# A new end of softmax attention with routing one pair sooner and 126 tiles, together with a new order of TensorE's groups in a pair

## The chip, the cores and the metric

One core of a Trainium2 chip runs the whole kernel as one program. Its engines are TensorE (PE, matmuls and transposes), VectorE (DVE), ScalarE (ACT), GpSimd (POOL) and SyncE (SP, which here only issues DMAs). Each engine works through its own list of instructions in order and waits on semaphores that the others raise. The metric is the device time of one execution in microseconds; lower is better.

## The reference, cut to what matters

An adaLN block on x of 8 batches, 512 rows and 128 columns in f32: a linear attention by features (16 heads), and then a second half that consists of softmax attention and a mixture of experts. This change lies mostly in the second half:

```python
xn = _rmsnorm(x, gamma1)                      # x: (8, 512, 128), 16 heads of 64
q = _rope(heads(xn @ q_w + q_b)); k = _rope(heads(xn @ k_w + k_b)); v = heads(xn @ v_w + v_b)
scores = jnp.where(causal, einsum('bhqd,bhkd->bhqk', q, k) / 8, -inf)
ctx = einsum('bhqk,bhkd->bhqd', softmax(scores), v)
attn_out = merge(ctx) @ o_w + o_b + xn
an = _rmsnorm(attn_out, gamma2)
shared = gelu(an @ sh_w1 + sh_b1) @ sh_w2 + sh_b2
aff = softmax(an @ router_w + router_b)       # 31 routed experts
topv, topi = top_k(aff, 3)                    # gates = the three largest
routed = sum over the 3 chosen experts of gate * (gelu(an @ re_w1 + re_b1) @ re_w2 + re_b2)
return shared + routed + an + attn_out
```

Both halves take a layer norm of x that is scaled and shifted by rows of a modulation (the adaLN part), and their results are gated and added to x.

## The kernel before, in words

**Setup and linear attention.** A loop `make_h` over the 8 batches norms x (four tiles of 128 rows each), then 64 steps do the linear attention, and a loop of four turns norms x again, two batches a turn (`normalise`, called from both loops; its work is DVE's). In the second loop POOL adds a bias row to 128x1024 elements beside it.

**Softmax attention.** 64 units, written out. A unit u is one batch and one **pair** of heads (8 pairs a batch). Each engine has its own written-out order for a unit, and the engines are staggered: in its unit u, PE computes the scores of pair u (`scores(u, t)` for the four blocks t of 128 queries), turns the probabilities into their transposes (`turn`), projects q and k two pairs ahead (`project_qk`), projects one tile of v four units ahead (`project_v(u + 4)`), multiplies the probabilities of the pair before with v (`context(u - 1)`), turns the inverse sums (`turn_inverse(u - 1)`) and multiplies one tile with the output weights (`output(u - 5)`). DVE takes each block's minimum (`minimum(u, t)`, both heads, scores are negated), rotates q and k of the next pair (`rotate`), copies the turned inverse (`save_inverse`) and v (`save_v`) out of bank 2, rounds q and k (`high_part`), scales the context (`scale_context`), and adds an output tile (`add_output`). ACT takes exponentials (`exp_p`), copies the turned probabilities (`save_pt`) and the projections (`save_raw`). POOL adds the rotated parts (`add_parts`) and makes the low parts (`low_part`). SP swaps the halves of q and k (`swap`, four DMAs each) and sends the inverse sums through DRAM (`spread_inverse`).

The waits that matter here:

```python
# PE, scores(u, t), t != 1:            pe.wait_ge(s_min, 8 * u + 2 * t)     # minimum of block t - 1 taken
# PE, scores(u, 1..3):                 pe.wait_ge(qk_lo, u * 2 + 2)         # POOL's low parts
# PE, project_v(c):                    pe.wait_ge(inv_saved, c - TB)        # save_inverse, same bank 2
# PE, context(u):                      pe.wait_ge(pT_ready, 4 * u + 4)
# DVE, save_v(c), half = c // TB:      if half >= 2: dve.wait_ge(c_done, (half - 1) * TB)
# DVE, minimum(u, t):                  dve.wait_ge(s_done, 8 * u + 2 * max(t, 1) + h + 1)
# DVE, rotate(which, u):               dve.wait_ge((q_swapped, k_swapped)[which], u * 64 + 64)
# ACT, save_raw(n, u):                 act.wait_ge((q_part, k_part)[n], u)
```

`v_sb` holds two groups of four v tiles, so `save_v(c)` must not overwrite a group before the contexts that read it are done: for c = u + 4 with u a multiple of 4 (u from 4 to 56, 14 units) it waits for `context(u - 1)`.

**Routing** of a batch is spread over the units of the next one by the `T_` constants (unit 8b + T): squares and their root on ACT (`t_squares`), `make_an`, the turn, logits, exponentials, `affinities`, `pick`, `choose`, `ranks` and `destinations`, and then POOL sends every row three times into `x_rows` by indirect DMAs (`send`, four DMAs for each of the three choices k, waiting for the choice before to have landed). What doesn't fit before unit 64 is done after the loop.

**Experts.** `tile_tables` works out which expert each tile of 128 sorted rows has; 32 steps of four tiles follow: SP fetches rows (`x_in`) and half of the weights, ACT the other half, PE turns, multiplies up and down, ACT applies the gelu, DVE scales (`scale_y`), POOL writes every tile out by an indirect DMA (`y_rows`). At last the three rows of each token are fetched, added, gated and stored.

## Time and profile before

| what | value |
|---|---|
| median of three runs | 1565.84 us (1554.7 to 1566.84) |
| profiled execution: time, span | 1560.98 us, 1559.2 us |
| busy over the span | PE 1206.0 us (77%), DVE 1100.0 us (71%), ACT 848.2 us (54%), POOL 888.2 us (57%) |
| 0 to 122 us: setup and `make_h` loop | PE 87 us busy, granted clock 0.69 to 0.75 |
| 122 to 440 us: linear attention | PE 273.16 us busy, clock 0.96 |
| 440 to 504 us: second norm | DVE 52.32 us, PE 7.86 us busy |
| 504 to 1260 us: softmax attention | PE 693.40 us, DVE 627.44 us, ACT 578.58 us busy, clock 0.99 |
| 1260 to 1275 us: last outputs | PE 10.66 us busy, clock 0.77 |
| 1275 to 1345 us: rest of routing | POOL 35.01 us, DVE 17.80 us busy, clock 0.52 |
| 1345 to 1362 us: start of the experts | PE 8.47 us busy |
| 1362 to 1527 us: experts | POOL 124.64 us busy and 128 gaps of 0.3 us between its DMAs |
| 1527 to 1559 us: gather and store | DVE 21.90 us busy |

The table shows which engine has least air in each stretch. An engine that is busy is not yet the one that sets the pace, so the stretches have to be read from the order of the instructions and from what each of them waited for.

### The profile page before, as it was taken

The numbers are of one execution on the slowest core, as the hardware profiler recorded it, in microseconds if no ns is written. First come the engines' busy times: TensorE is split into PE (matmuls) and PEld (weight loads), VectorE is DVE, ScalarE is ACT, GpSimd is POOL, SyncE is SP. The second block draws the span as 40 slices with busy tenths as digits, with TensorE's granted clock in tenths as the row PEclk, the third lists the DMA queues.
The fourth block names the chain that finished last, engine by engine and source line by source line (L and its number), as shares of the span: only waits on it lengthen the run. The fifth ranks groups of instructions, "written<-read, shape, count | busy, mean of one in ns | idle before, by whom it ended". The sixth has DMA issues, their size and how long they took to land.

```text
span 1559.2 us, 31448 instructions
## 1 busy us (share of the span) xinstructions
PE 1206.0 (77%) x10372; PEld 835.3 (54%) x10372; DVE 1100.0 (71%) x2962; ACT 848.2 (54%) x2096; POOL 888.2 (57%) x726
## 2 busy tenths in 40 slices
PE   5885989999921799999999999999998851288750
PEld 2343666666621456666666666666665541266650
DVE  7764777777767587788988888898988824044335
ACT  3443444454423477787877878787787721032220
POOL 0226877787522454454584765858575524377773
PEclk7676999999965799999999999999999975599885
DMA  9999950000100222222232322323222211387746
GB/s 335 409 409 408 327 63 2 2 2 3 42 1 0 54 70 74 71 72 72 67 94 67 86 77 70 89 71 88 76 78 69 69 35 51 78 240 210 204 125 224
DMA packets 144552, 178.65 MB, mean 115 GB/s; under 512 B 23664, under 2 KB 106640, under 8 KB 144272
## 3 DMA queue, kind: packets, MB, share of 16 engines
q1 hardware_dynamic: 128016, 153.50, 32.5%
q0 software_dynamic: 7168, 14.79, 2.7%
q10 hardware_dynamic: 9216, 8.43, 1.9%
q8 instruction: 84, 1.38, 0.4%
q14 instruction: 68, 0.56, 0.1%
HBM read 59.37 MB, written 87.91 MB: 94 GB/s over the span
## 4 chain that ended last, share of the span: by engine, by line
PE 25%; DVE 16%; issue 16%; POOL 15%; SPq 10%; DMA 10%; ACT 7%; DVEq 0%; ACTq 0%; POOLq 0%
PE bank L865 16%; SPq L417 7%; POOL y_rows L601 7%; DMA slab_k<-slab_k 3%; POOL x_rows L565 3%; PE pt_banks L865 3%; DMA inv_rows<-rinv_t 3%; PE pt_banks L1105 3%; SPq L429 2%; PE bank L934 2%; PE bank L991 1%; DVE q_hl L1525 1%; DMA mod_store<-inv_rows 1%; DMA x_rows<-t_rows,dest 1%; POOL k_hl L551 1%
## 5 line engine op out<-in xcount | busy, mean ns | idle before, releaser
L545 POOL TENSOR_TENSOR slab_k<-slab_q 128x512 f32<-128x512 f32 x128 | 184.9, 1457 | 250.4 <-DVE slab_q L1520 233.9
L748 ACT ACTIVATE slab_v<-pt_banks 128x256 f32<-128x256 f32 (+3 forms) x256 | 179.7, 702 | 123.7 <-PE pt_banks L1105 123.3
L743 ACT ACTIVATE slab_q<-slab_q,low 128x128 f32<-128x128 f32 (+2 forms) x384 | 219.3, 573 | 26.4 <-DVE low L1534 25.9
L1534 DVE CUSTOM_DVE_ANT_0 slab_q<-bank,const 128x128 f32<-128x128 f32 (+2 forms) x384 | 180.0, 504 | 34.2 <-PE bank L865 33.2
L1520 DVE TENSOR_TENSOR slab_q<-slab_k,rope 128x1024 f32<-128x1024 f32 x128 | 167.5, 1328 | 25.1 <-DMA slab_k<-slab_k 24.9
L1105 PE MATMUL pt_banks<-const,slab_q 128*128 128x128 f32 x1024 | 154.0, 283 | 25.2 <-ACT slab_v L748 25.0
L865 PE MATMUL bank<-k_hl,q_hl 64*128 64x256 f32 (+2 forms) x1152 | 152.3, 369 | 21.1 <-DVE low L1534 11.4
L601 POOL DMA_INDIRECT y_rows<-slab_v,slab_q x128 | 124.6, 974 | 56.7 <-issue 38.7
L865 PE MATMUL bank<-slab_v,mod_store 128*64 128x512 f32 (+3 forms) x1024 | 152.0, 439 | 5.8 <-issue 5.8
L1105 PEld LDWEIGHTS pt_banks<-const,slab_q 128*128 128x128 f32 x1024 | 108.6, 141 | 84.3 <-ACT slab_v L748 51.7
L509 POOL TENSOR_SCALAR work<-work,small 128x512 f32<-128x512 f32 x64 | 127.7, 1996 | 44.3 <-ACT work L665 40.9
L865 PE MATMUL bank<-x_hl,w_hl 128*128 128x512 f32 x384 | 123.2, 431 | 3.0 <-POOL x_hl L538 3.0
L865 PEld LDWEIGHTS bank<-k_hl,q_hl 64*128 64x128 f32 x1152 | 89.0, 186 | 61.8 <-issue 26.0
L565 POOL DMA_INDIRECT x_rows<-t_rows,dest x96 | 102.0, 1063 | 30.2 <-issue 22.0
L865 PEld LDWEIGHTS bank<-slab_v,mod_store 128*64 128x64 f32 x1024 | 69.7, 136 | 89.1 <-issue 77.7
L855 ACT ACTIVATE slab_k<-bank,w_in 128x128 f32<-128x128 f32 x128 | 36.6, 368 | 142.2 <-PE bank L865 141.3
L511 POOL TENSOR_SCALAR kf<-kf 128x512 f32<-128x512 f32 x64 | 95.2, 1487 | 19.7 <-ACT kf L665 15.4
L551 POOL TENSOR_TENSOR q_hl<-slab_k,q_hl 128x512 fp32r<-128x512 f32 x64 | 90.5, 1414 | 23.3 <-DVE q_hl L1525 23.3
L756 ACT ACTIVATE slab_k<-bank,cols 128x512 f32<-128x512 f32 x128 | 87.3, 682 | 26.9 <-DVE slab_q L1520 22.5
L1439 DVE TENSOR_TENSOR sq_qkn<-pt_banks,const 128x512 f32<-128x512 f32 x128 | 82.1, 682 | 17.2 <-PE pt_banks L865 17.2
L1754 DVE COPY slab_k<-bank 128x512 f32<-128x512 f32 x32 | 22.1, 690 | 99.9 <-PE bank L1259 97.5
L865 PE MATMUL pt_banks<-work,kf 64*128 64x128 f32 x1024 | 76.3, 290 | 9.1 <-POOL work L509 8.6
(279 smaller groups left out, 2677.3 us busy)
## 6 DMA issues: line engine op xcount, KB each, us to landing
x_rows<-slab_x SPq DMA_DIRECT2D x5, 13000.0 KB, 80.4
slab_k<-slab_k SPq DMA_DIRECT2D x512, 64.0 KB
mod_store<-inv_rows SPq DMA_DIRECT2D x128, 128.0 KB
slab_q<-x_rows SPq DMA_DIRECT2D x128, 65.0 KB
w_in<-w_rows ACTq DMA_DIRECT2D x64, 128.5 KB
w_in<-w_rows SPq DMA_DIRECT2D x64, 128.5 KB
w_rows<-in_w SPq DMA_DIRECT2D x2, 2048.0 KB, 56.2
picks<-y_rows SPq DMA_DIRECT2D x4, 768.0 KB, 4.8
```

The costliest lines, as they stand in the source:

```text
L417: sp.dma_start(raw[32 * k:32 * k + 32, 2 * which + 1, :], raw[32 * (k ^ 1):32 * (k ^ 1) + 32, 2 * which, :]).then_inc((q_swapped, k_swappe ...
L509: nc.gpsimd.tensor_scalar(qf[:, s % HALF, c], qf[:, s % HALF, c], EXP_LOW, wfeat, ALU.max, ALU.mult).then_inc(qw_ready, 1)
L545: nc.gpsimd.tensor_tensor((q_rot, k_rot)[which][:, u % 2, :], part[:, 2 * which, :], part[:, 2 * which + 1, :], ALU.add).then_inc((q_ready ...
L551: nc.gpsimd.tensor_tensor(hl[:, 1].bitcast(F32R), (q_rot, k_rot)[which][:, u % 2, :], hl[:, 0], ALU.subtract).then_inc(qk_lo, 1)
L565: nc.gpsimd.indirect_dma_start(x_rows, bass.IndirectOffsetOnAxis(dest[:, b % 2, at:at + 1], 0), t_rows[:, b % 2, t, :], None).then_inc(sen ...
L601: nc.gpsimd.indirect_dma_start(y_rows, bass.IndirectOffsetOnAxis(slot_id[:, r, t:t + 1].bitcast(U32), 0), y_sb[:, r, t, :], None).then_inc ...
L743: nc.scalar.activation(pr, pr, ACT.Exp, bias=low[:, t, h:h + 1], scale=-1.0, accum_out=rsum[:, u % 2, t, h:h + 1]).then_inc(p_exp, 1)
L748: nc.scalar.activation(pt[:, :, 0:t + 1, t * P:(t + 1) * P], pt_banks[:, :, 0:(t + 1) * P].rearrange("p h (k q) -> p h k q", q=P), ACT.Cop ...
L865: return nc.tensor.matmul(o, l, r, start=start, stop=stop, **kw)
L1105: m = nc.tensor.transpose(bank[5 + h][:, k * P:(k + 1) * P], prob[t][:, h, k * P:(k + 1) * P], ident)
L1520: v.tensor_tensor(part[:, k, :], raw[:, k, :], rope[:], ALU.mult).then_inc((q_part, k_part)[which], 1)
L1534: v.tensor_tensor_reduce(out=prob[t][:, h, :], in0=bank[3 + h][:, score_cols(t)], in1=mask_b[:, SEQ - n:SEQ], scale=1.0, scalar=3e38, op0= ...
```

## The change

- PE in unit u: `project_qk(1)` and `turn_inverse` now come before `turn(u - 1, 3)`, `project_v` right behind it, `output` before `turn(u, 1)`. ACT copies the q projection before `save_pt(u - 1, 3)`. DVE copies the inverse between the two rotations, and v before `minimum(u, 2)`.
- Routing steps have smaller `T_` constants; `t_squares` moves into the middle of ACT's unit.
- After the loop: the last four outputs go to four banks; the last two batches are sent from a tile `rows_end` that has a row for each choice, so that their 24 indirect DMAs have no wait between them; SP fetches its first weights before it waits for the rows.
- 126 of the 128 tiles are computed (`USED`, the most that the sorted rows can fill).
- `normalise` makes two DVE operations on each tile in place of one on a tile and two on four tiles.

```diff
+USED = (ROWS * TOPK + NR * (P - 1)) // P          # 126
-        A3D = 5
+        A3D = 4
-        T_SQUARE, T_AN, T_TURN, T_LOGIT, T_EXP, T_SOFT, T_PICK, T_CHOOSE, T_RANK, T_SEND = (13, 14, 15, 16, 17, 18, 19, 20, 21, 22)
+        T_SQUARE, T_AN, T_TURN, T_LOGIT, T_EXP, T_SOFT, T_PICK, T_CHOOSE, T_RANK, T_SEND = (13, 13, 14, 15, 16, 17, 18, 19, 20, 21)
+        def tiles_in(i):
+            return min(STEP, USED - i * STEP)
...
# SP, start of the experts
-            for par in range(2):
-                sp.wait_ge(sent[par], SENT * NB // 2)
             sp.wait_ge(t_done_all, 4)
             sp.wait_ge(w_laid, 48)
+            for i in range(RING):
+                sp.load(sp_rows[0:STEP // 2], row_tab[0:1, i * STEP:i * STEP + STEP // 2])
+                for t in range(STEP // 2):
+                    fetch_half(i, t)
             for i in range(STEPS):
                 sp.load(sp_rows, row_tab[0:1, i * STEP:(i + 1) * STEP])
+                if i == 0:
+                    for par in range(2):
+                        sp.wait_ge(sent[par], SENT * NB // 2)
...
# POOL, after the loop
-            for b in range(NB):
+            for b in range(NB - 2):
                 for k in range(TOPK):
                     if b * PAIR + T_SEND + k + 1 >= UNITS:
                         send(b, k)
-                if b * PAIR + T_TURN + 1 >= UNITS:
-                    add_an(b)
+            for b in (NB - 2, NB - 1):
+                pool.wait_ge(copied3, b - NB + 3)
+                to = dest_end[:] if b == NB - 1 else dest[:, b % 2]
+                pool.wait_ge(dest_ready, b + 1)
+                for n in range(TB * TOPK):
+                    nc.gpsimd.indirect_dma_start(x_rows, bass.IndirectOffsetOnAxis(to[:, n:n + 1], 0),
+                                                 rows_end[:, b % 2, n // TOPK, n % TOPK, :], None).then_inc(sent[b % 2], 16)
+            add_an(NB - 1, rows_end[:, 1, :, 0, 0:D])
...
# ACT, unit u
-                if u:
-                    save_pt(u - 1, 3)
                 if u + 2 < UNITS:
                     save_raw(0, u + 2)
+                if u:
+                    save_pt(u - 1, 3)
                 exp_p(u, 1)
                 if u + 2 < UNITS:
                     save_raw(1, u + 2)
+                if batch_at(u, T_SQUARE) is not None:
+                    t_squares(...)                 # before: behind exp_p(u, 3)
                 exp_p(u, 2)
...
# ACT, after the loop
-            t_squares(NB - 1)
             gate_exp(NB - 2)
+            t_squares(NB - 1, rows_end[:, 1, :, 0, 0:D])
+            copy_rows(NB - 2, 0, t_rows[:, 0, :, 0:D])         # 128x1536, Copy
             save_an(NB - 1)
+            copy_rows(NB - 1, 1, rows_end[:, 1, :, 0, 0:D])    # 128x1024
             gate_exp(NB - 1)
...
# PE, unit u
                 if u + 2 < UNITS:
                     project_qk(0, u + 2)
-                if u:
-                    turn(u - 1, 3)
                 if u + 2 < UNITS:
                     project_qk(1, u + 2)
                 if u:
                     turn_inverse(u - 1)
+                    turn(u - 1, 3)
+                if u + TB < UNITS:
+                    project_v(u + TB)
                 scores(u, 2)
                 if u:
                     context(u - 1)
                 scores(u, 3)
                 turn(u, 0)
                 routing(u)
-                if u + TB < UNITS:
-                    project_v(u + TB)
-                turn(u, 1)
                 if u >= 5:
                     output(u - 5)
+                turn(u, 1)
...
# PE, after the loop
+            output(UNITS - 5)
             context(UNITS - 1)
-            for o in range(UNITS - 5, UNITS):
-                output(o)
+            for i in range(4):
+                if i == 3:
+                    pe.wait_ge(o_added, UNITS - 4)
+                output(UNITS - 4 + i, bank[(3, 4, 0, 1)[i]])
             phase_end(pe, b_done)
-            logits(b6, bank[2])                                # b6's logits now fall in unit 63
...
# DVE, normalise
                 for t in range(tiles):
-                    m = v.tensor_scalar(hrow[:, t, :], one(x_all, g * tiles + t), mean(t), rstd(t), ALU.subtract, ALU.mult)
+                    m = v.scalar_tensor_tensor(hrow[:, t, :], one(x_all, g * tiles + t), mean(t), row(t, scale1), ALU.subtract, ALU.mult)
                 link(m, chain, count)
-                for k, op in ((scale1, ALU.mult), (shift, ALU.add)):
-                    for b in range(batches):
-                        m = v.tensor_tensor(h, h, mod_all[...].to_broadcast([P, TB, D]), op)     # 128x512
-                    if k == scale1:
-                        link(m, chain, count + 1)
+                for t in range(tiles):
+                    m = v.scalar_tensor_tensor(hrow[:, t, :], hrow[:, t, :], rstd(t), row(t, shift), ALU.mult, ALU.add)
...
# DVE, unit u
-                for which in range(2):
-                    if u + 1 < UNITS:
-                        rotate(which, u + 1)
+                if u + 1 < UNITS:
+                    rotate(0, u + 1)
                 if u:
                     save_inverse(u - 1)
+                if u + 1 < UNITS:
+                    rotate(1, u + 1)
+                if u + TB < UNITS:
+                    save_v(u + TB)
                 minimum(u, 2)
                 for which in range(2):
                     if u + 1 < UNITS:
                         high_part(which, u + 1)
                 minimum(u, 3)
-                if u + TB < UNITS:
-                    save_v(u + TB)
                 if u:
                     scale_context(u - 1)
                 routing(u)
...
# DVE, after the loop: logit_bias(b6) gone, make_an(7) writes rows_end and comes first
```

## Rows read from the trace of the kernel before

**Rows 1.** Waits in the softmax loop: who waited for whom, sum, times, longest

```profile
DVE slab_q L1520 <- DMA slab_k<-slab_k: 24.9, 34, 1.5
```

**Rows 2.** Timeline of PE: `turn_inverse(12)` and, 48 units later, `turn_inverse(60)`

```profile
671.18 0.27 PE L1113 MATMUL bank<-const,rinv 128*8 128x128 f32 x1
...
1226.86 0.27 PE L1113 MATMUL bank<-const,rinv 128*8 128x128 f32 x1
```

**Rows 3.** Timeline of PE, inverse to inverse: start, duration, what, [idle before]

```profile
1017.97 0.27 PE L1113 MATMUL bank<-const,rinv 128*8 128x128 f32 x1
...
1018.89 2.38 PE L865 MATMUL bank<-slab_v,mod_store 128*64 128x512 f32 x16
1021.19 0.98 PE L865 MATMUL bank<-k_hl,q_hl 64*128 64x512 f32 x6
...
1025.27 0.88 PE L1105 MATMUL pt_banks<-const,slab_q 128*128 128x128 f32 x6
1025.90 0.94 PE L865 MATMUL bank<-x_hl,w_hl 128*128 128x512 f32 x3
1027.05 1.09 PE L1105 MATMUL pt_banks<-const,slab_q 128*128 128x128 f32 x8 [0.21 <-ACT slab_v L748]
1027.90 0.94 PE L865 MATMUL bank<-x_hl,w_hl 128*128 128x512 f32 x3
1028.68 0.27 PE L1113 MATMUL bank<-const,rinv 128*8 128x128 f32 x1
```

**Rows 4.** Timeline of DVE in the unit that follows

```profile
1026.71 0.28 DVE L1534 CUSTOM_DVE_ANT_0 slab_q<-bank,const 128x128 f32<-128x128 f32 x1
...
1027.93 2.32 DVE L1520 TENSOR_TENSOR slab_q<-slab_k,rope 128x1024 f32<-128x1024 f32 x2
...
1030.37 0.54 DVE L1534 CUSTOM_DVE_ANT_0 slab_q<-bank,const 128x384 f32<-128x384 f32 x1
...
1031.42 1.50 DVE L1525 CAST q_hl<-slab_k 128x512 fp32r<-128x512 f32 x1
...
1034.40 0.68 DVE L1555 COPY mod_store<-bank 128x512 f32<-128x512 f32 x1
```

**Rows 5.** Timelines of DVE and POOL: a late rotation, and two additions

```profile
616.15 1.82 DVE L1520 TENSOR_TENSOR slab_q<-slab_k,rope 128x1024 f32<-128x1024 f32 x1 [0.69 <-DMA slab_k<-slab_k]
...
1029.26 3.38 POOL L545 TENSOR_TENSOR slab_k<-slab_q 128x512 f32<-128x512 f32 x2 [4.79 <-DVE slab_q L1520]
```

**Rows 6.** Timeline of PE behind a batch's `t_squares`

```profile
1050.56 1.09 PE L1105 MATMUL pt_banks<-const,slab_q 128*128 128x128 f32 x8 [1.69 <-ACT slab_v L748]
```

**Rows 7.** Timeline of PE: the second and the last of the five last outputs

```profile
1265.97 1.13 PE L865 MATMUL bank<-wo,ctx_t 128*128 128x128 f32 x8 [1.70 <-DVE ao_all L1568]
...
1272.61 1.84 PE L865 MATMUL bank<-wo,ctx_t 128*128 128x128 f32 x8 [0.47 <-DVE ao_all L1568]
```

**Rows 8.** Groups on POOL, 1275 to 1345 us: busy, mean ns, idle before and releasers

```profile
L565 POOL DMA_INDIRECT x_rows<-t_rows,dest x32 | 31.1, 972 | 11.1 <-issue 7.3 <-POOL t_rows L561 3.8
```

**Rows 9.** The chain of waits, its last piece before the experts: start, length

```profile
1341.94 2.28 DMA x_rows<-t_rows,dest
```

**Rows 10.** Timeline of DVE behind the loop: `make_an(7)` and batch 6's destinations

```profile
1292.15 0.18 DVE L1589 RECIPROCAL t_ms<-t_ms 128x4 f32<-128x4 f32 x1 [15.23 <-ACT t_ms L771]
...
1302.53 0.17 DVE L1642 CAST dest<-slab_v 128x12 uint32<-128x12 f32 x1
```

**Rows 11.** Timeline of PE: the second turn of expert rows

```profile
1354.61 1.12 PE L1259 MATMUL bank<-const,slab_q 128*128 128x128 f32 x4 [3.33 <-DMA slab_q<-x_rows]
```

**Rows 12.** Groups from 1200 us on: POOL's writes of the expert results

```profile
L601 POOL DMA_INDIRECT y_rows<-slab_v,slab_q x128 | 124.6, 974 | 56.7 <-issue 38.7 <-DVE slab_v L1768 18.0
```

**Rows 13.** Timeline of DVE in one turn of the second norm

```profile
472.67 2.19 DVE L1507 SCALAR_TENSOR_TENSOR sq_qkn<-work,ms,rows 128x128 f32<-128x128 f32 x8 [0.19 <-DVE ms L1503]
475.30 3.98 DVE L1359 TENSOR_SCALAR work<-x_all,mv,std 128x128 f32 x8 [0.44 <-DVE sq_qkn L1507]
479.46 1.29 DVE L1364 TENSOR_TENSOR work<-work,mod_store 128x512 f32<-128x512 f32 x2 [0.17 <-DVE work L1359]
```

100 lines of the change are left out of this document (57 added, 43 removed).

## The prediction, made blind

> **What bounds the kernel now.** I read the busy shares by stretch first (the table): the softmax loop takes 756 of 1559.2 us, with PE busy 92% of it at nearly full clock, DVE 83%; behind it lie 70 us in which no engine is busy for more than half of the time, and then 165 us that POOL fills. So three questions: what paces a unit of the loop, what chain runs behind it, and what paces the experts.
>
> A unit: the timeline of PE [rows 3] shows one of the fastest, 10.71 us from inverse to inverse. One projection takes 0.78 us (1027.90 to 1028.68), yet `turn(u - 1, 3)` starts 1.15 us after the one before it: 0.37 us idle, for ACT's copy of the turned block. The rest, 10.34 us, is back to back. The mean unit is longer: 48 units took 555.68 us [rows 2], 11.58 each, 92.6 for the eight of a batch. The 6.9 us above 8 x 10.71 are the routing's matmuls, the stall behind `t_squares` (1.69 us at one turn [rows 6]), and DVE running late: routing adds work to it in six of eight units, and rotations waited 24.9 us for swapped halves [rows 1].
>
> Behind the loop the bound is a chain. POOL's 32 indirect DMAs take 0.97 us each with 0.3 us between [rows 8], and in groups of four each waits for the group before to land (2.28 us from the last start [rows 9]). From the end of the loop (the last output ends at 1274.45, its addition at 1274.8) to the last landing at 1344.22 it is 69.4 us. The experts are paced by POOL: 128 writes of 0.974 us and 0.30 us gaps [rows 12], with no idle time but the first 18 us.
>
> **Part 1: the order in a pair.** *What it removes.* Between `turn(u - 1, 2)` and `turn(u - 1, 3)` now lie two projections, so the 0.37 us go: 60 units x 0.37 = 22 us. If another wait took that place at once, nothing.
>
> *Swaps.* SP takes `spread_inverse` before the next swaps, and it waits for `save_inverse`, which stood behind the rotation that waits for the swap before: a ring. Now the copy stands before the second rotation, so SP starts 1.2 us earlier (a rotation is half of 2.32 us [rows 4]) and the second rotation comes later. Most of the 24.9 us should go; DVE's other waits took up a part of them, so I count 9 us (bounds 0 and 24.9).
>
> *What it adds, first.* `save_v(u + 4)` moves from behind `minimum(u, 3)` to before `minimum(u, 2)`. When u is a multiple of 4 it waits for `context(u - 1)`, because the context still reads the group of v that it overwrites. But PE does `context(u - 1)` after `scores(u, 2)`, and `scores(u, 3)` waits for `minimum(u, 2)`. Before, the minimum was taken beside the context, which lasts 2.30 us (1018.89 to 1021.19 [rows 3]). Now PE ends the context, DVE copies v (0.68 us), takes the minimum (1.05 us, 1030.37 to 1031.42 [rows 4]), and only then PE goes on: 0.68 + 1.05 + 0.1 for handing over = 1.83 us idle, in 14 units (u = 4, 8 to 56): 26 us. Queued behind the waiting `save_v` are both casts, `minimum(u, 3)`, the context's scaling and routing, for which POOL's low parts and ACT's exponentials wait. The bounds are 0, if DVE is late enough in these units anyway, and 26 with what follows.
>
> *What it adds, second.* POOL starts adding q's rotated parts when the first rotation ends. Before, DVE went straight on to the second rotation, and POOL was kept out: its two additions took 3.38 us and ended at 1032.64 [rows 5], 2.4 us after the second rotation, which is 1.2 for each. Now DVE does a copy of 0.2 us first, POOL gets in, and the second rotation is kept out until the addition ends. The rotation at 616.15 us [rows 5] shows that case: 1.82 us in place of 1.16, while POOL was adding. So the second rotation ends some 1.1 us later. In exchange the q cast, 1.50 us and ending with the additions [rows 4], finds POOL done, because `save_v` filled that time. DVE's round is about even; but `minimum(u, 2)`, on which PE waits, comes 1.1 + 0.68 us later in it. Counted from the start of `turn(u - 1, 2)`, PE needs 0.63 for it, 2 x 0.78 for the projections, 0.92 for the inverse and `scores(u, 2)`, 0.85 for the next turn, 0.78 for v and 2.30 for the context [rows 3]: it wants that minimum at 7.04. DVE begins 0.1 after the same point: 1.22 for two minima and the inverse, 1.16 for a rotation, then POOL's 1.2, 1.16, 0.62 for v and 1.05 [rows 4, 5]: 6.5 to 6.6. So nothing is lost in a unit without routing. Where routing made DVE late by 1.0 to 1.6 us (about three units of eight, since `t_squares` gives it time to recover) PE pays 0.4 to 0.9 us, 2 us a batch, 13 us in all. The bounds are 0 and 1.1 us in all 60 units, 66 us.
>
> `project_v` waits for `save_inverse`; by the same count PE arrives at 3.2 us and the copy is done at 2.8, so it costs nothing unless DVE is late, and then it is the same lateness. `t_squares` in mid-unit holds back `exp_p(u, 2)`, `save_pt(u, 0)` and so `turn(u, 1)`: before, it held back `turn(u, 3)` of the next unit; I take the same price. The sends move to units 6, 7 and 0 of the batch and collide with POOL's additions as before. The sum for the loop is 22 + 9 - 26 - 13 = **8 us lost**.
>
> **Part 2: the end.** *Outputs.* Four outputs ran from 1265.97 to 1274.8, 8.8 us, each waiting for the addition of the last. In four banks they run back to back: 1.13 us for the first and 1.84 for the others [rows 7] are 6.7, and 0.3 for the addition: 2 us gained (4 if the clock, which the longer ones show to have fallen, stays up).
>
> *Routing.* `logits(6)` are done in unit 63, `send(5, 0)` and `send(5, 1)` and `add_an(6)` in the loop. `t_squares(7)` no longer waits for sends, and takes from the end of the loop about 3.3 us with its table load; from `make_an(7)` to the destinations of batch 6 DVE needs 10.4 us [rows 10]: 13.7. Meanwhile POOL does `send(5, 2)`. Then 24 DMAs of 1.27 us are 30.5 us, and the last lands 1.3 us after its end (2.28 from its start): 45.5 us in place of 69.4, **24 us gained**. The two new copies of 1536 and 1024 columns on ACT lie beside DVE's 10.4 us; the second stands ahead of `gate_exp(7)` and could delay batch 7, but POOL is busy with batch 6 for 15 us by then. Batch 7's destinations would have to be 9 us later than I count before POOL waits.
>
> *Start of the experts.* The second turn began 10.4 us after the last landing, with 3.3 us of waiting for its rows [rows 11]; in the 7 us before, SP issued eight row fetches and four of weights, 0.6 us each. The four of weights now go ahead: 2.5 us gained. *Tiles*: two writes fewer, 2 x 1.27 = 2.5 us.
>
> **Part 3: the norms.** In the second loop a turn spent 3.98 us on eight TENSOR_SCALARs, and four TENSOR_TENSORs of 0.65 us (two rows of 1.29). Eight SCALAR_TENSOR_TENSORs of the same size take 2.19 us [rows 13], so the 3.98 hold 1.8 us or more in which POOL's addition of 1024 columns, which starts at the same time, kept DVE out. Sixteen new ones cost 4.4 us, and 6.2 if they are kept out too, against 6.6 and one link more before. I take 0.5 x 4 = 2 us; the first norm loop, where PE's matmuls lie beside, adds nothing in this sum (bounds 0 and 10 for both). The Trainium skill (SBUF — State Buffer, "Who interferes with whom") says that a DVE instruction with two SBUF inputs contends with a GpSimd instruction that reads SBUF, and the new form has two such inputs; by that rule the new form waits as long as the old and this part gives the 2 us, without it 9. The late rotation, which has two such inputs [rows 5], agrees.
>
> **Sum.** 2 + 24 + 2.5 + 2.5 + 2 - 8 = 25 us, from the profiled execution's own 1560.98: 1536. That execution stands 5 us below the median of the three runs, whose spread is 12 us.
>
> **Rivals.** *The new order gains as meant* (chance 0.20): the wait at multiples of 4 is covered and the lock costs nothing. For: DVE and PE wait for each other so closely that a late DVE might hide it. Against: the wait is structural, PE has nothing between context and `scores(u, 3)`. Loop +22 + 9 - 5 = +26: 1502. *The order costs more* (0.13): stalls on POOL's low parts, which `scores(u + 1, 1)` wants the moment they are ready by my count, and on the sends behind them, add 0.3 to 0.4 us a unit, 20 us: 1555. *Slower* (0.06): the lock puts its 1.1 us on PE's path in every unit, 66 us in place of 13; it decides once `minimum(u, 2)` ends more than 0.4 us later than I find in units without routing: 1589. *The end doesn't shorten* (0.05): the DMAs of `rows_end` or their queue are slower without the waits between, say the 1.9 us a DMA that would fill the old time: 1557. What speaks against it is that 128 such DMAs run in a row at 1.27 us [rows 12]. My forecast (0.56) covers 1520 to 1548. The range 1506 to 1556 leaves out most of the first rival's lower half, the slower case and a little more.
>
> What a measurement can tell from no change is about 1%, 15.7 us: faster means below 1550. The forecast and the first rival are below it; the second and the fourth count as the same for the most part: faster 0.77, same 0.16, slower 0.07.
>
> **What the profile after would show.** A unit with u not a multiple of 4 and no routing near 10.4 us; an idle of 1.8 us on PE before the last scores of each fourth unit, released by DVE's minimum; second rotations of 1.8 to 2.4 us in most units; almost no wait of rotations for DMAs. Behind the loop, 24 indirect DMAs at 1.27 us without a gap, and 45 to 46 us to the last landing; 126 writes. I am wrong if units 4, 8, 12 are as short as the others, if the mean of 48 units is below 11.3 us or above 12.1, or if POOL waits for batch 7.

## The result, and the profile after

The changed kernel takes 1553.6 us (median of 17 runs, 1547.3 to 1563.76), the kernel before 1566.7 (17 runs on the same chips). The ratio is 0.9919, with a 95% interval of 0.9897 to 0.9941: 12.7 us, or 9 to 16, where 25 to 30 were forecast. The range held the time; the size was off by half.

Where it went is read from three marks in the two profiled executions (spans 1559.2 and 1554.3 us): `turn_inverse(0)`, which opens the loop, `turn_inverse(63)` at its end, and the end of the span. To the first mark they took 539.2 and 539.7 us, from the first to the second 720.3 and 747.8, from there to the end 299.7 and 266.9. So the loop lost 28 us (8 foreseen), and what lies behind it gained 33 (31 foreseen).

Timeline of PE, the changed kernel, the two calls that stand against [rows 2]:

```profile
673.35 0.27 PE L1144 MATMUL bank<-const,rinv 128*8 128x128 f32 x1
...
1250.41 0.27 PE L1144 MATMUL bank<-const,rinv 128*8 128x128 f32 x1 [0.25 <-ACT slab_q L766]
```

That is 577.1 us for the 48 units, 12.02 each, against 555.7 and 11.58. Put in a table by the place of a unit in its batch, from one `turn_inverse` to the next (n mod 8, mean of n = 9 to 60, us; read off the same timeline), the difference sits in few places:

```
n mod 8       0      1      2      3      4      5      6      7
before    12.42  11.07  11.02  11.51  11.24  12.87  11.30  11.13
after     12.41  10.62  11.29  10.67  13.10  14.47  11.33  12.04
```

Places 1 and 3 gain 0.45 and 0.84, as the new order should. Places 0 and 4 have the `save_v` that waits for the context. At 4 it shows in full. At 0 it is hidden, because routing one pair sooner took work out of that place (without the wait it takes 10.75 us, and 11.84 with routing at its old places: `v4_late` and `v4_T` below). Place 5 has `t_squares`. What one sees on PE, from the context of a unit that is a multiple of 4 to the unit behind the squares (start, duration, what, [idle before]):

```profile
1047.98 2.37 PE L896 MATMUL bank<-slab_v,mod_store 128*64 128x512 f32 x16
1052.17 0.96 PE L896 MATMUL bank<-k_hl,q_hl 64*128 64x512 f32 x6 [1.81 <-DVE low L1568]
...
1053.60 2.05 PE L896 MATMUL bank<-wo,ctx_t 128*128 128x128 f32 x8
...
1065.52 1.06 PE L896 MATMUL bank<-wo,ctx_t 128*128 128x128 f32 x8
1069.03 0.66 PE L1136 MATMUL pt_banks<-const,mod_store 128*128 128x128 f32 x4 [2.45 <-ACT slab_v L771]
...
1071.40 2.85 PE L896 MATMUL bank<-x_hl,w_hl 128*128 128x512 f32 x6
```

and on DVE beside the first of these:

```profile
1050.47 0.69 DVE L1589 COPY mod_store<-bank 128x512 f32<-128x512 f32 x1 [1.90 <-PE bank L896]
1051.08 0.55 DVE L1568 CUSTOM_DVE_ANT_0 slab_q<-bank,const 128x384 f32<-128x384 f32 x1
```

The 1.81 us before `scores(u, 3)` are the wait that the prediction described (1.83). New is what follows: an output (four products, which the trace shows as eight matmul instructions) takes 2.05 us, and one unit later 1.06. It is the same again behind the squares: two projections take 2.85 us, elsewhere 1.63. The windows tell why (us, then busy time and count of PE, PEld, DVE, ACT, POOL, then PE's granted clock as a share of 2.4 GHz, DMA share, GB/s):

```profile
1048.00:1052.00 4.00, 2.36 (x18) 1.04 (x16) 2.10 (x5) 1.62 (x6) 1.27 (x1) 1.00 0.38 115
1052.00:1056.00 4.00, 3.83 (x27) 3.41 (x28) 3.56 (x13) 2.16 (x7) 2.65 (x2) 0.70 0.33 81
...
1068.00:1072.00 4.00, 2.97 (x22) 2.58 (x23) 2.22 (x13) 3.19 (x11) 3.00 (x4) 0.83 0.29 86
1072.00:1076.00 4.00, 4.00 (x20) 2.93 (x20) 2.35 (x4) 2.66 (x7) 1.32 (x2) 0.74 0.06 20
```

After PE has stood idle for 1.8 or 2.5 us its granted clock drops to 1.2 GHz for a part of the next windows, though PE is then busy nearly all the time. It does not drop every time: in the 48 units it did behind 2 of the 11 waits of 1.81 us, and behind 5 of the 6 of some 2.45 us. In the loop of the kernel before it never does (mean 1.00 from 540 to 1259 us), not even behind the two longest idle times there, 1.89 and 2.39 us. The prediction had priced the idle times of the loop by their length alone.

Waits in the loop and its end (504 to 1290 us): sum, times, longest. The last line stands against [rows 1]:

```profile
PE bank L896 <- DVE low L1568: 31.4, 20, 1.8
PE pt_banks L1136 <- ACT slab_v L771: 21.8, 15, 2.6
...
DVE slab_q L1554 <- DMA slab_k<-slab_k: 1.0, 1, 1.0
```

Behind the loop: PE's last outputs, against [rows 7]; POOL's two groups of row DMAs (1298 to 1345 us), against [rows 8]; the last of them in the chain of waits, against [rows 9]; and POOL's writes of results (from 1200 us), against [rows 12]:

```profile
1293.92 3.81 PE L896 MATMUL bank<-wo,ctx_t 128*128 128x128 f32 x32 [2.80 <-DVE ctx_t L1596]
...
L615 POOL DMA_INDIRECT x_rows<-rows_end,dest x12 | 11.6, 970 | 11.4 <-DVE dest L1680 8.0 <-issue 3.4
L615 POOL DMA_INDIRECT x_rows<-rows_end,dest_end x12 | 11.6, 966 | 3.7 <-issue 3.7
...
1341.21 2.29 DMA x_rows<-rows_end,dest_end
...
L624 POOL DMA_INDIRECT y_rows<-slab_v,slab_q x126 | 122.8, 975 | 54.1 <-issue 38.1 <-DVE slab_v L1807 16.0
```

The last addition ends at 1298.05 and the last row lands at 1343.5: 45.4 us, foreseen 45.5. Batch 7 never keeps POOL waiting. From `turn_inverse(63)` to that addition it is 10.6 us (15.3 before), and POOL starts writing 15.9 us after the last landing (17.9 before).

### The profile page after: what moved, and what is told of

Read it like the earlier page. It is cut to its first block, busy times and chain, and to the rows that moved or that the text cites. A ratio compares the mean times of both kernels' runs of the same rounds, so it can differ in the third digit from the quotient of the medians.

```text
span 1554.3 us, 31443 instructions
## 1 busy us (share of the span) xinstructions
PE 1208.1 (78%) x10362; PEld 847.9 (55%) x10362; DVE 1076.0 (69%) x2994; ACT 850.3 (55%) x2096; POOL 901.6 (58%) x718
## 4 chain that ended last, share of the span: by engine, by line
PE 48%; DVE 18%; issue 12%; POOL 10%; ACT 9%; DMA 2%; DVEq 0%; SPq 0%; ACTq 0%; POOLq 0%
PE bank L896 34%; POOL y_rows L624 7%; PE pt_banks L1136 7%; PE pt_banks L896 3%; DVE slab_q L1568 2%; PE bank L965 2%; DVE slab_q L1554 1%; PE bank L1022 1%; POOL x_rows L615 1%; DVE sq_qkn L1473 1%; DVE work L1461 1%; ACT spare L701 1%; ACT work L688 1%; DVE kf L1461 1%; ACT slab_q L766 1%
## 5 line engine op out<-in xcount | busy, mean ns | idle before, releaser
L562 POOL TENSOR_TENSOR slab_k<-slab_q 128x512 f32<-128x512 f32 x128 | 207.7, 1638 | 212.1 <-DVE slab_q L1554 212.0
L1554 DVE TENSOR_TENSOR slab_q<-slab_k,rope 128x1024 f32<-128x1024 f32 x128 | 171.1, 1338 | 1.1 <-DMA slab_k<-slab_k 1.0
L1136 PEld LDWEIGHTS pt_banks<-const,slab_q 128*128 128x128 f32 x1024 | 114.7, 144 | 41.2 <-issue 24.4
L896 PE MATMUL bank<-x_hl,w_hl 128*128 128x512 f32 x384 | 111.6, 428 | 5.3 <-POOL x_hl L555 3.0
L582 POOL DMA_INDIRECT x_rows<-t_rows,dest x72 | 73.8, 1026 | 21.7 <-issue 16.5
L1589 DVE COPY mod_store<-bank 128x512 f32<-128x512 f32 x64 | 44.1, 689 | 60.5 <-PE bank L896 60.2
```

What stands on the lines that cost most here:

```text
L562: nc.gpsimd.tensor_tensor((q_rot, k_rot)[which][:, u % 2, :], part[:, 2 * which, :], part[:, 2 * which + 1, :], ALU.add).then_inc((q_ready ...
L896: return nc.tensor.matmul(o, l, r, start=start, stop=stop, **kw)
L1136: m = nc.tensor.transpose(bank[5 + h][:, k * P:(k + 1) * P], prob[t][:, h, k * P:(k + 1) * P], ident)
L1554: v.tensor_tensor(part[:, k, :], raw[:, k, :], rope[:], ALU.mult).then_inc((q_part, k_part)[which], 1)
```

## The experiments

Each kernel is named by its edit; PE, DVE, ACT and POOL stand for the engines. Ratios are to the kernel before, with 95% intervals. Whole times have to be read with care: up to `turn_inverse(0)`, in code that most of these edits don't touch, the profiled executions took from 526.7 to 546.6 us, with a mean granted clock between 0.92 and 0.97 in 122 to 380 us, and where that comes from stays open. So the readings below rest on the stretch from `turn_inverse(12)` to `turn_inverse(60)` (48 units, six batches), which I call the 48 units. They come from one profiled execution of each kernel. Units in which the clock stays up repeat well from kernel to kernel (place 6 takes 11.31 to 11.34 us in all batches of `after`, `v4_fill` and `after_fill`); whether the clock falls does not, so each difference below is read together with the number of falls. All kernels, with the same table by place:

```
                       us   ratio, interval         48 units | n mod 8: 0     1     2     3     4     5     6     7
before              1566.7                             555.7      12.42 11.07 11.02 11.51 11.24 12.87 11.30 11.13
after               1553.6  0.9919 [0.9897, 0.9941]    577.1      12.41 10.62 11.29 10.67 13.10 14.47 11.33 12.04
end_only            1555.5  0.9929 [0.9893, 0.9966]    581.0      11.01 11.21 11.68 11.47 11.35 16.43 11.13 12.35
order_only          1591.0  1.0152 [1.0099, 1.0205]    576.7      14.11 10.52 11.16 11.08 12.85 10.84 13.55 11.77
v4_late             1519.7  0.9681 [0.9625, 0.9737]    559.7      10.75 10.62 11.28 10.67 11.08 15.31 11.32 11.99
squares_end         1554.2  0.9926 [0.9895, 0.9957]    573.2      12.64 10.61 11.29 10.67 12.92 10.57 14.60 12.01
v4_T                1526.4  0.9737 [0.9695, 0.9779]    552.4      11.84 10.86 10.97 11.11 10.64 11.06 13.55 11.78
v4_ln               1533.3  0.9786 [0.9750, 0.9822]    552.2      10.74 10.60 11.29 10.67 11.06 14.14 11.34 11.94
end_T               1531.7  0.9770 [0.9717, 0.9824]    558.5      13.25 11.03 10.74 11.36 11.39 12.79 11.30 11.35
order_v4            1556.1  0.9923 [0.9895, 0.9951]    552.3      11.86 10.87 10.98 11.07 10.65 11.06 13.55 11.78
v4_fill             1509.4  0.9675 [0.9622, 0.9728]    547.2      10.74 10.62 11.28 10.66 11.11 13.34 11.32 11.84
v4_T_inv            1581.6  1.0110 [1.0075, 1.0146]    589.9      11.57 11.23 12.95 12.22 11.66 12.16 13.55 12.91
v4_T_split          1519.4  0.9731 [0.9674, 0.9788]    549.2      11.95 10.86 10.96 11.11 10.64 11.37 12.60 11.79
vall_T              1521.9  0.9729 [0.9679, 0.9779]    553.9      11.83 10.87 11.17 11.11 10.64 11.06 13.56 11.78
after_fill          1543.6  0.9869 [0.9826, 0.9912]    569.2      12.87 10.61 11.29 10.67 12.73 13.34 11.33 11.83
```

### The two halves by themselves

**end_only** is the changed kernel with the order of before in the loop (ACT's copy of the q projection goes back behind `save_pt(u - 1, 3)` too):

```diff
 # PE, after project_qk(0, u + 2)
+turn(u - 1, 3)
 project_qk(1, u + 2)
 turn_inverse(u - 1)
-turn(u - 1, 3)
-project_v(u + TB)
...
 # DVE
-rotate(0, u + 1); save_inverse(u - 1); rotate(1, u + 1); save_v(u + TB)
+rotate(0, u + 1); rotate(1, u + 1); save_inverse(u - 1)
 ...
 minimum(u, 3)
+save_v(u + TB)
```

> The changed kernel with the groups of a pair of TensorE, VectorE and ScalarE back in the order of the kernel before; the new end, the normalisation, 126 tiles and the routing one pair sooner stay. Theory: the loss between turn_inverse(12) and (63) of the changed kernel comes from the order of the groups, so this one keeps the 33 us gained behind the loop and loses at most the squares in mid-pair (some 5 us): 1535 us, 0.98 of the kernel before. Rival: the routing one pair sooner makes the loop slower by itself (the squares in mid-pair); then most of the 28 us stays lost, and this kernel is near 1553 us.

Measured 1555.5 us: the rival. The 48 units took 581.0, 25 more than before, with the order of before; the gain behind the loop is there (268.2 us from `turn_inverse(63)` on). Place 5 takes 16.43 us. PE's timeline there:

```profile
1066.25 0.66 PE L1136 MATMUL pt_banks<-const,mod_store 128*128 128x128 f32 x4 [3.62 <-ACT slab_v L771]
1066.74 1.49 PE L896 MATMUL bank<-wo,ctx_t 128*128 128x128 f32 x8
```

PE waits 3.62 us for `save_pt(u, 0)`, and then the output takes 1.49 us instead of 1.06. The waits there are 3.19 to 3.62 us long, and the clock fell behind all six.

**order_only** is the kernel before with the new order alone (the same diff the other way).

> The kernel before with nothing changed but the order of the groups in a pair (TensorE's and VectorE's groups, ScalarE's save_raw(0) ahead of save_pt(3)). Theory: VectorE's save_v waits for a context of the same pair in every fourth pair; the kernel is slower than before by some 20 us, 1587 us, 1.013. Rival: the order is a gain or costs nothing and the loss of the loop is the squares': 1560 to 1566 us.

Measured 1591.0, as the theory had it: the order by itself makes the kernel slower. Places 0 and 4 take 14.11 and 12.85 us, and PE waited 26.5 us, 15 times, for a minimum. The clock fell behind 5 of the 11 waits in the 48 units: at place 0 the units without a fall took 13.05 us, the others 14.65 to 16.18. The two halves don't add: minus 11 and plus 24 would be 1580, and together they gave 1554. The table shows why. With the new order, routing one pair sooner costs the loop nothing (576.7 and 577.1 us for the 48 units): place 5 rises from 10.84 to 14.47, but place 6 falls from 13.55 to 11.33 and place 0 from 14.11 to 12.41 (1.1 of these 1.7 us are clock falls that `after` did not have at this place; it had five behind the squares instead). With the old order there is nothing at 6 to give back, and place 5 alone rises by 3.6.

### The wait for the context

**v4_late** moves `save_v` in every fourth unit only:

```diff
-if u + TB < UNITS:
+if u + TB < UNITS and u % TB:
     save_v(u + TB)
 minimum(u, 2)
 ...high parts...
+if u + TB < UNITS and u % TB == 0:
+    save_v(u + TB)
 minimum(u, 3)
```

> The changed kernel with VectorE's save_v(u+4) of every fourth pair (u a multiple of 4), the ones that wait for context(u-1), moved behind the high parts and ahead of minimum(u,3); the other pairs' stay. Theory A (the wait for the context is the loss, 14 times, with the fall of TensorE's clock that follows it in half of them): pairs at multiples of 4 take 12.4 and 13.7 us from turn_inverse to turn_inverse, a plain one 10.6 to 11; the kernel gains 14 x 2.2, some 30 us, and comes to 1524 us. Rival (the context is late in these pairs anyhow, the wait only changes its place): within 5 us of the changed kernel, 1550 us.

Measured 1519.7 us, ratio 0.9681: 34 us by the medians, 24 by the loop of the profiled executions (747.8 to 723.8). Places 0 and 4 fall to 10.75 and 11.08. The wait of PE for a minimum is now

```profile
PE bank L896 <- DVE low L1568: 5.7, 6, 1.1
```

25.7 us less in 14 fewer waits, 1.83 each. But place 5 got longer, from 14.47 to 15.31:

```profile
1042.26 1.11 PE L1136 MATMUL pt_banks<-const,mod_store 128*128 128x128 f32 x4 [2.46 <-ACT slab_v L771]
...
1040.00:1044.00 4.00, 1.74 (x10) 1.41 (x12) 1.92 (x7) 3.49 (x10) 3.11 (x5) 0.72 0.37 102
1044.00:1048.00 4.00, 4.00 (x19) 3.39 (x18) 2.40 (x10) 2.45 (x9) 1.68 (x3) 0.50 0.10 35
```

The idle time is the same 2.46 us as after. What differs is the clock: it fell in all six batches here and in five there, and in two of them, this one among them, it was down for longer (units of 16.2 us against 14.5 at the same places of `after`).

**vall_T** puts `save_v` late in all units, on top of `v4_T` (below).

> The same kernel (1526 us) with save_v ahead of minimum(u,3) in all pairs, not in every fourth alone. Theory (an early save_v matters only where it waits for a context): within 5 us of 1526 us. Rival (each early save_v that doesn't wait gains VectorE's chain something, or the late one holds turn_inverse of the next pair): 10 us slower.

Measured 1521.9 us and 553.9 for the 48 units against 552.4: where `save_v` waits for nothing, its place is worth 1.5 us at most.

### The squares

ACT's block in mid-pair, in the changed kernel (the first square, and the two loads of tables around the root):

```profile
1063.21 0.30 ACT L791 ACTIVATE t_rows<-ao_all 128x128 f32<-128x128 f32 x1
...
1064.50 1.28 ACT L794 ACT_TABLE_LOAD   x1
...
1066.11 1.28 ACT L766 ACT_TABLE_LOAD   x1
```

It holds ACT from 1063.21 to 1067.39, 4.2 us, of which 2.56 are table loads.

**squares_end** takes it back to the end of ACT's unit and makes DVE scale in the next one:

```diff
-t_squares(b)            # ACT, ahead of exp_p(u, 2)
+t_squares(b)            # ACT, at the end of unit T_SQUARE
...
-make_an(b)              # DVE, at the end of the same unit
+make_an(b)              # DVE, next unit, ahead of minimum(u, 2)
```

> The changed kernel with ScalarE's squares and root of the routing back at the end of its pair, and the scaling that needs them (make_an) on VectorE in the next pair ahead of minimum(u,2) instead of at the end of the same pair; the transposes that read it stay where they are. Theory B (the squares in mid-pair hold up save_pt(u,0), and the fall of TensorE's clock behind it): the pairs with the squares take 14.7 us against 11, six times in the loop, so some 18 us go: 1536 us. Rival (ScalarE catches up within two pairs, the time is set by VectorE): within 5 us of the changed kernel.

Measured 1554.2 us, no gain in the whole time, as the rival had it, and 3.9 us less for the 48 units: place 5 falls to 10.57, place 6 rises from 11.33 to 14.60. The stall moved with the block. There PE waits twice, 1.79 and 1.21 us, and the clock fell in none of the six batches, so this loss is not the clock's.

**v4_T** keeps the late `save_v` and routes batches 0 to 5 at the places of the kernel before; only batch 6 goes one pair sooner, as the new end needs:

```diff
 def batch_at(u, first):
+    b, r = divmod(u - first - 1, PAIR)
+    if b < NB - 2 and r == 0:
+        return b if b >= 0 and u < UNITS else None
...
+# ACT, end of unit 13 of a batch
+t_squares(b) for b < NB - 2
```

> The kernel with save_v late in every fourth pair, and besides it the routing of batches 0 to 5 at the places of the kernel before (squares at the end of ScalarE's pair 13, make_an in pair 14, everything behind it one pair later); batch 6 alone one pair sooner, as the new end needs it. Theory: in the run with the late save_v the pair with the squares still takes 15.3 us against 11, since ScalarE's squares, root and two table loads (4.2 us in a row) stand ahead of two exponentials and a save_pt, and TensorE's clock then falls; with make_an a whole pair later they are hidden as in the kernel before (12.9 us): 6 x 2.5, some 15 to 20 us less than that run's 1520, 1503 us. Rival: the squares only move their cost to the next pair, as in the run with the squares at the end (14.6 us there): 1518 us.

Measured 1526.4 us: the whole time is not below that of `v4_late` (0.9737 against 0.9681, on different chips), nearer to the rival's 1518 than to the theory's 1503, but the 48 units fell by 7.3 (559.7 to 552.4), where 15 to 20 were expected. Place 5 is 11.06 but place 6 has 13.55: the block at the end of ACT's unit stands ahead of `save_pt(u, 2)` and the exponentials of the next unit, and PE waits twice:

```profile
1045.66 1.09 PE L1144 MATMUL pt_banks<-const,slab_q 128*128 128x128 f32 x8 [1.55 <-ACT slab_v L776]
...
1049.38 2.38 PE L904 MATMUL bank<-slab_v,mod_store 128*64 128x512 f32 x16 [1.21 <-issue]
```

The first wait is for ACT's copy; what ended the second, the profile doesn't name. With the idle time in two shorter pieces the clock stayed up in all six batches.

**end_T** is the same routing in `end_only`, so the new end with nothing of the rest changed for batches 0 to 5.

> The kernel before with the new end, normalisation and 126 tiles, TensorE's groups in the old order, and the routing of batches 0 to 5 at its old places; batch 6 alone one pair sooner. Theory: of the new end with the old order (1555.5 us) the loop lost 25 us between turn_inverse(12) and (60), 3.6 us in each pair with the squares in mid-pair and 1.2 in each pair behind; that goes back, and the gain behind the loop of 31 us shows: 1534 us. Rival: the loop's loss has another source than the squares' place: 1550 us.

Measured 1531.7 us, as expected: 24 us less than `end_only`, and 22.5 of them in the 48 units (581.0 to 558.5). This is the gain of the new end alone, 35 us by the medians. Its 48 units are still 2.8 above before (place 0, 13.25 against 12.42). One unit accounts for that: the clock fell in it behind 1.91 us of idle time, and it took 16.72 us, where the others at its place took 11.6 to 13.7.

**v4_ln** tries a shorter block, on `v4_late`:

```diff
-activation(t_ms, t_ms, ACT.Sqrt, bias=eps_col, scale=1.0 / D)      # and DVE's reciprocal
+activation(t_ms, t_ms, ACT.Ln, bias=eps_col, scale=1.0 / D)
+activation(t_ms, t_ms, ACT.Exp, scale=-0.5)
```

> The kernel with save_v late in every fourth pair, the squares in mid-pair, but the root by two activations, Ln and Exp at scale -0.5, in place of Sqrt and VectorE's reciprocal, so that the two table loads of 1.28 us around the root need not be. Theory (the length of ScalarE's block in mid-pair, 4.2 us, is what costs; a shorter one stays under TensorE's cover and the clock does not fall): if the loads go, the block is 1.9 us, the pairs with the squares come from 15.3 to 12 us or less, 7 x 3.5, some 22 us: 1497 us. Rival (the squares' wait for the last output, or make_an on VectorE, costs it): no more than 5 us less than the run with save_v late alone. If ScalarE still loads a table twice, nothing changes.

Measured 1533.3 us. It tells nothing of a shorter block, because the loads stayed:

```profile
1040.61 1.28 ACT L795 ACT_TABLE_LOAD   x1
...
1042.21 1.28 ACT L797 ACT_TABLE_LOAD   x1
```

The Trainium skill (ScalarE: Activation LUTs, "Table sets: the hidden batching unit") says that one set holds both exp and ln, so that ln and then exp need one load. Here the built program loads before Ln and again before Exp, in every batch. The whole time was longer than `v4_late`'s (0.9786 against 0.9681). In the profiled executions 7 us of that stand ahead of `turn_inverse(0)` (541.5 against 534.5), where nothing was changed; the rest stays open. The 48 units were 7.5 us shorter (552.2), with place 5 at 14.14. The idle time of PE there is 2.54 us, a little longer than `v4_late`'s, but its clock fell in two of the six batches of this execution, in all six of `v4_late`'s. So one execution holds both cases side by side, a batch in which the clock stayed up and the next one:

```profile
953.74 0.65 PE L1139 MATMUL pt_banks<-const,mod_store 128*128 128x128 f32 x4 [2.54 <-ACT slab_v L772]
...
1045.23 1.12 PE L1139 MATMUL pt_banks<-const,mod_store 128*128 128x128 f32 x4 [2.54 <-ACT slab_v L772]
...
954.00:958.00 4.00, 4.00 (x34) 3.34 (x33) 2.80 (x12) 3.62 (x11) 2.43 (x4) 1.00 0.14 49
1045.00:1049.00 4.00, 3.77 (x21) 3.20 (x22) 1.33 (x11) 2.20 (x7) 2.66 (x3) 0.57 0.24 75
```

The first of these units took 13.49 us, like the three others without a fall, the second 14.98; the third case, with the clock down for longer, 15.88. A clock that sometimes falls is a source of spread.

**v4_T_split** leaves only the root at the end of the unit, on `v4_T`, and puts POOL's `add_an` ahead of the send:

```diff
 save_pt(u, 0)
+squares(b), no root            # unit 13, b < NB - 2
...
-squares and root(b)            # end of the unit
+root(b)
```

> The same kernel (1526 us) with ScalarE's four squares of batches 0 to 5 taken out of the block at the end of pair 13 and put behind save_pt(u,0) of that pair, so that only the root and its two table loads are left at the end, and with GpSimd's add_an ahead of that pair's send instead of behind it. Theory: the block at the end falls from 4.2 to 2.9 us, TensorE's waits of 1.55 and 1.21 us behind it by 1 us in all, and the 12.0 us pair behind gets shorter by up to 0.5: 6 x 1.5, 1517 us. Rival: the squares only stand in front of other exponentials, and nothing changes: 1526 us.

Measured 1519.4 us; the 48 units 549.2, 3.2 less than `v4_T`. Place 6 fell from 13.55 to 12.60, place 5 rose by 0.3, place 7 didn't move (11.79), so `add_an`'s place is worth nothing. In the 48 units that is a third of the 9 us that were expected, and less than the intervals of whole times can tell.

### The clock by itself

**v4_fill** gives PE something to do in the idle time, in the pairs with the squares alone. The products are overwritten by the output, so that what is computed stays the same:

```diff
 def output(o, to=bank[1]):
     ...waits...
+    if batch_at(o + 5, T_SQUARE) is not None:
+        for _ in range(12):
+            mm(to[:, 0:P], ident, ident)
     for p in range(TB):
```

> The kernel with save_v late in every fourth pair and the squares in mid-pair, and in the pairs with the squares TensorE is given 12 more 128x128 products ahead of the output (written to the output's place and overwritten by it), some 1.6 us of work for the 2.5 us in which it waits for save_pt(u,0). The output is unchanged. Theory (the fall of TensorE's granted clock to 1.2 GHz behind that idle time costs as much again as the idle time): the clock stays at 2.4 GHz, the pairs with the squares come from 15.3 us to 13.5 us, and the loop from turn_inverse(12) to (60) from 559.7 to some 549 us although TensorE has more to do. Rival (the fall has another cause, or costs nothing): 15.3 us as without them, loop 560 us.

Measured 1509.4 us; the 48 units 547.2, place 5 at 13.34. It is the lowest median and the shortest loop (707.7 us against 723.8 in `v4_late`), though the ratios of the two, taken on different chips, can't be told apart. The twelve products are 24 matmul instructions and take 2.84 us, not the 1.6 that were expected. PE has that much more work in each of these units, and the units are 2 us shorter:

```profile
1026.64 2.84 PE L896 MATMUL bank<-const 128*128 128x128 f32 x24
1029.32 1.06 PE L896 MATMUL bank<-wo,ctx_t 128*128 128x128 f32 x8
1030.22 0.60 PE L1136 MATMUL pt_banks<-const,mod_store 128*128 128x128 f32 x4
...
1026.00:1030.00 4.00, 4.00 (x37) 3.64 (x35) 3.14 (x10) 3.96 (x9) 3.42 (x5) 1.00 0.43 109
1030.00:1034.00 4.00, 4.00 (x34) 3.33 (x33) 2.67 (x12) 3.66 (x11) 2.59 (x3) 1.00 0.25 78
```

The same turn that took 1.11 us behind the idle time takes 0.60. In this experiment nothing but the idle time and the clock differ, and of the two it is the clock: in `v4_ln` the units with 2.54 us idle and the clock up took 13.49 us, and those here, with no idle time, 13.40 to 13.43 in five batches of six (12.96 in the first). So the price of the clock is shown and not argued: 12.5 us in six batches, 2.1 each.

**after_fill** does the same to the changed kernel as it is.

> The changed kernel as it is, save_v early in all pairs, with the 12 more products of TensorE in the pairs with the squares alone. The output is unchanged. Theory: the waits for save_pt(u,0) and for the context stay, and only the fall of TensorE's clock behind the squares goes, as in the kernel with the late save_v (there 559.7 to 547.2 us between turn_inverse(12) and (60), 15.3 to 13.3 us for the pair): here 14.5 to some 12.5 us, 577 to 564 us, in all some 1540 us. Rival: behind the early save_v the clock's fall is mostly that of the multiples of 4, and the products gain under 4 us: 573 us, 1550 us.

Measured 1543.6 us; the 48 units 569.2, 7.9 less than after, place 5 at 13.34 as in `v4_fill` and not at 12.5. The two stand 22.0 us apart, with 11 waits for the context in the 48 units: 2.0 each, a little over the 1.83 us of idle time, as the clock fell behind two of them here. So of the changed kernel's loss some 8 us were the clock behind the squares, between what theory and rival had.

### The place of save_inverse

**v4_T_inv** undoes one swap on DVE, on `v4_T`:

```diff
-rotate(0, u + 1); save_inverse(u - 1); rotate(1, u + 1)
+rotate(0, u + 1); rotate(1, u + 1); save_inverse(u - 1)
```

> The kernel with save_v late in every fourth pair and the routing of batches 0 to 5 at its old places (1526 us), and besides it VectorE's save_inverse back behind both rotations. The prediction's step: with save_inverse between the rotations the GpSimd adds keep the second rotation out for 1.1 us a pair, so this undoing would gain 13 us: 1513 us. Theory now (the second rotation starts at once behind save_inverse, and it is GpSimd's add that starts late): nothing is gained from that, and TensorE's project_v waits for save_inverse up to 1.0 us longer a pair, so the loop gets slower by 0.3 to 1.0 us a pair: 1545 us or more.

Measured 1581.6 us; the 48 units 589.9 against 552.4, and the whole loop 770.8 against 714.4. PE's `project_v` now waits for the copy (504 to 1290 us; the first line is `v4_T`, the second `v4_T_inv`):

```profile
PE bank L904 <- DVE rinv_t L1590: 5.8, 21, 0.7
```

```profile
PE bank L904 <- DVE rinv_t L1590: 57.9, 50, 2.1
```

52 us more waiting for 56 us more time. The prediction's step, by which the undoing would have gained 13 us, is refuted.

**order_v4** is the new order alone in the kernel before, with the late `save_v` in every fourth unit.

> The kernel before with the new order of the groups alone, and save_v late in every fourth pair. Theory: the order alone made the kernel 24 us slower (1591), by pairs of 14.1 and 12.9 us at multiples of 4 against 12.4 and 11.2; with them gone the new order is a gain, plain pairs being 10.5 to 10.8 us against 11.1: 1591 - 16 x 2.2, 1555 us, somewhat faster than before. Rival: the new order has other costs (pairs 12.9 and 13.6 us where make_an stands): 1566 us or more.

Measured 1556.1 us, as expected; the 48 units 552.3, 3.4 less than before.

## Why the prediction was right and wrong

Five of the kernels stand in a row in which each differs from the next in one thing as far as these 48 units go, so that the 21.4 us which they lost come apart (forecast for the same 48 units: terms per batch or per fourth unit, by their number in the stretch):

```
                                                    48 units   step    forecast
before                                                 555.7
new order, save_v late (order_v4; v4_T 552.4)          552.3   - 3.4   -14.4   (22 + 9 - 13, times 48/60)
routing sooner, squares in mid-pair, clock up (v4_fill) 547.2  - 5.1     0
save_v early at multiples of 4 (after_fill)            569.2   +22.0   +20.1   (11 waits x 1.83)
clock no longer held up behind the squares (after)     577.1   + 7.9     0
                                                               +21.4   + 5.7
```

Of the 15.7 us between the two sums, 11.0 are the order's gain, counted too high, 7.9 are the clock, counted as nothing, and 1.9 the price of the wait; the 5.1 us that routing one pair sooner gained with the clock up go the other way.

**The wait for the context** was right in place, mechanism and price: 1.83 us worked out from the copy, the minimum and the hand-over [rows 3, 4]; the waits that `v4_late` took away were 1.83 long, and 2.0 with the clock's falls behind two of the eleven. It was the largest loss in the change, and its cure is to move one call in every fourth unit.

**"I take the same price"** for `t_squares` in mid-unit is the first step that failed. The row it rested on [rows 6] has 1.69 us idle; the idle time became 2.45 us. By its length alone it would have been cheap: with the clock held up the 48 units are 5.1 us better than with the squares at their old places. But behind 2.45 us PE's clock fell in five of the six batches, behind the 1.44 to 1.69 us of the kernel before in none, and this cost 7.9 us here, 12.5 without the early `save_v`. In the old order routing one pair sooner cost 22.5 us, wait and clock together (`end_only` against `end_T`). The prediction had the sign of this in its hands: [rows 7] show outputs of 1.84 us against 1.13 at a fallen clock, and it was used only for the last outputs.

**22 + 9 us from the order** is the second. The 0.37 us went where a unit is plain: places 1 to 4 are together 1.3 us shorter in `order_v4` than before (43.57 against 44.84 us), 0.3 a unit. It did not go where routing stands: places 5 and 6, with the squares between them, take 24.6 us against 24.2, and place 7 takes 11.78 against 11.13. The step's own warning, "if another wait took that place at once, nothing", held in three units of eight, and in part at place 2: of the changed kernel's seven units there each waits some 0.35 us for `save_inverse`'s copy, and most of them 0.2 for the inverse itself. The swaps' waits went as foreseen, from 24.9 to 1.0 us, but no time that they brought shows in the table; that they overlapped with waits that stayed is argued, not shown. Nor is it shown that the copy's new place is what took them away: in `v4_T_inv`, where it stands behind both rotations again, they are 1.5 us.

**The lock, 13 us lost**, was wrong as a mechanism. In a plain unit of the changed kernel DVE does, and POOL beside it:

```profile
1011.65 1.18 DVE L1554 TENSOR_TENSOR slab_q<-slab_k,rope 128x1024 f32<-128x1024 f32 x1
1012.74 0.27 DVE L1582 COPY rinv_t<-bank 8x128 f32<-8x128 f32 x1
1012.94 1.20 DVE L1554 TENSOR_TENSOR slab_q<-slab_k,rope 128x1024 f32<-128x1024 f32 x1
...
1012.97 3.56 POOL L562 TENSOR_TENSOR slab_k<-slab_q 128x512 f32<-128x512 f32 x2 [3.25 <-DVE slab_q L1554]
```

The first rotation ends at 1012.83. POOL begins 0.14 us later, but DVE's copy, which overlaps the rotation's end, puts the second rotation at 0.11: the rotation is first, by 0.03 us, and it is POOL that waits (3.56 us for two additions of 1.27). So the second rotation took 1.20 us for 50 of the 62 pairs from pair 2 on, not "1.8 to 2.4 us in most units". For seven of the others POOL was already adding when it began, and it lasted until 1.1 us after the end of that addition: 1.36 to 2.21 us in all. The Trainium skill (SBUF — State Buffer, "Who interferes with whom") says that the order of issue decides which of the two is blocked, and the trace agrees in these two cases; the prediction had the contention right and the order wrong. The third case comes once in each of five batches, in place 7. There the rotation waits for two additions although its record begins 0.15 us before the first of them; POOL was still at an indirect DMA when it began:

```profile
1085.08 0.97 POOL L582 DMA_INDIRECT x_rows<-t_rows,dest  x1 [0.30 <-issue]
1085.93 3.67 DVE L1554 TENSOR_TENSOR slab_q<-slab_k,rope 128x1024 f32<-128x1024 f32 x1
...
1086.08 1.20 POOL L588 TENSOR_TENSOR ao_all<-ao_all,t_rows 128x512 f32<-128x512 f32 x1
1087.23 1.27 POOL L562 TENSOR_TENSOR slab_k<-slab_q 128x512 f32<-128x512 f32 x1
```

The lock's 13 us of loss did not come, nor did most of the order's 31 us of gain, so this error brought the forecast nearer to the measured time; that was luck. For `save_inverse` at its new place the step "it costs nothing unless DVE is late" was nearly right (5.2 us of waits of `project_v` in 18 units). What it didn't price is the place itself: behind both rotations the new order loses 56 us.

**The end** was right: forecast against measured, us gained, outputs 2 against 4.7 (the clock stayed up, 32 matmul instructions in 3.81 us, and `output(59)` went ahead), routing 24 against 24.0, start of the experts 2.5 against 2.0, tiles 2.5 against 2.2. The sum is 31 against 32.9. One rival was priced wrongly by itself: 1557 us with indirect DMAs spaced by 1.9 us doesn't come out of its own terms, since 24 DMAs at 1.9 instead of 1.27 are 15 us, which gives 1551; it did not happen.

**The norms** were right too: 2 us. Timeline of DVE in the same turn as [rows 13]:

```profile
475.45 3.98 DVE L1397 SCALAR_TENSOR_TENSOR work<-x_all,mv,mod_store 128x128 f32 x8 [0.55 <-DVE sq_qkn L1541]
479.58 2.19 DVE L1400 SCALAR_TENSOR_TENSOR work<-work,std,mod_store 128x128 f32<-128x128 f32 x8
481.99 1.64 DVE L1374 BATCH_NORM_STATS2 stats<-x_all 128x6 f32 x8 [0.23 <-DVE work L1400]
```

The first eight still take 3.98 us beside POOL's addition, and the turn is 0.46 us shorter, four times. The rule of the Trainium skill cited there, by which the new form waits as long as the old, holds; of the 9 us that would have come without it nothing is seen. In the time to `turn_inverse(0)`, which varies by 20 us, 2 us can't be told.

Left open: why the time ahead of the loop varies, why place 6 of the new order gains nothing, and why the same idle time lets the clock fall in one batch and not in the next.

## What to carry to other kernels

Price an idle time of TensorE not by its length alone: look at the granted clock in the windows behind the longest idle times of the trace, and treat a stall that grows past them as one that may cost twice. When an order is changed so that a copy into a double buffer comes sooner, ask in which iterations it must wait for the reader of the old content, and leave it late in those alone. And when a change has halves, measure each: here one half lost 24 us alone and the other gained a third of what it could (11 of 35), and moving one call in every fourth unit, with some work for an idle engine, gave back more than the change had lost in the loop (707.7 us against 720.3 before and 747.8 after).
